# VectorE adds a tile's two weighing sums, keys are transposed for the values, and the time sums move half a tile

### Which function is being tuned?

```python
# signature: dx[t] is the step of the path, levels are running tensors of 8, 64, 512, 4096 numbers
_, sigs = jax.lax.scan(step, init, dx)
h = sigs @ W.T + b                                    # 128 features for each step
# attention
x = layernorm(h)
K = jnp.einsum('bnd,ed->bne', x, Wa)
attn = softmax(jnp.einsum('bqd,bkd->bqk', x, K) + causal_mask)
h = h + x + jnp.einsum('bqk,bkd->bqd', attn, K)
# experts
xt = layernorm(h)
probs = softmax(xt @ router_w.T + router_b)
topk_p, topk_i = top_k(probs, 2)
h = h + sum over the two experts e of topk_p[e] * (gelu(xt @ w1[e].T + b1[e]) @ w2[e].T + b2[e])
```

### Which lines change?

- VectorE adds a tile's two partial sums, and `path_of` multiplies the one sum: one matmul less for each tile.
- The values `kk` are no longer made by matmuls of their own: `kT_of` transposes the keys `kT` in two groups of four and two, and ScalarE copies each group (`kk_copy`).
- `path_of` of tile i-1 moves from between the halves of tile i to behind the second half; ScalarE's copy of it (`h_of`) moves behind the exponentials.
- GpSimd's addition of `hb` and `x1` (`save_h`) moves from position 1 to position 3, and there waits for the first half of that tile.
- VectorE's router probabilities and first choice move from position 2 to position 3.

The new semaphores `summed`, `kk_psum` and `kk_ready` are declared beside the others.

```diff
@@ -511,6 +511,9 @@
                         rows_ready(b - 3)
                         for m in range(2 if b < B + 2 else T):
                             scatter(b - 3, m)
+                    if i == 3 and att:
+                        after(pool, main_done, 2 * T * b + 7 if tok else 0)
+                        save_h(b - 1)
                     if this and s == 0:
                         pool.wait_ge(pk_lo, n + 1)
                         products3(n, 2)
@@ -519,8 +522,6 @@
                         pool.wait_ge(a3_lo, 2 * n + 1)
                         products2(n + 1, 0)
                         products2(n + 1, 1)
-                    if i == 1 and att:
-                        save_h(b - 1)
                     if ahead and s == 2:
                         products3(n + 1, 0)
                         products3(n + 1, 1)
@@ -614,9 +615,13 @@
 
             def k_copy(a):
                 act.wait_ge(k_psum, a + 1)
-                a_.activation(kT[:], psW[:, 0:T * P], ACT.Copy)
-                a_.activation(kk[:, 4:6, :], psW[:, T * P:(T + 2) * P], ACT.Copy)
-                a_.activation(kk[:, 0:4, :], psO[:].rearrange("p (k e) -> p k e", e=D), ACT.Copy).then_inc(k_ready, 1)
+                a_.activation(kT[:], psW[:, 0:T * P], ACT.Copy).then_inc(k_ready, 1)
+
+            def kk_copy(a, h):
+                act.wait_ge(kk_psum, 2 * a + h + 1)
+                ks = (slice(0, 4), slice(4, T))[h]
+                a_.activation(kk[:, ks, :], psO[:, 0:(4, 2)[h] * D].rearrange("p (k e) -> p k e", e=D), ACT.Copy)\
+                    .then_inc(kk_ready, 1)
 
             def exp_of(a, gi):
                 act.wait_ge(negmax_ready, NG * a + gi + 1)
@@ -649,6 +654,10 @@
                         k_copy(a)
                     if i == 3 and fin:
                         x2T_copy(f, 0)
+                    if i == 3 and att:
+                        kk_copy(a, 0)
+                    if i == 4 and att:
+                        kk_copy(a, 1)
                     if prep and s == 0:
                         pk_upper(n, hh)
                     if i >= 4 and att:
@@ -659,8 +668,6 @@
                         norm_of(b - 1, hb[:, a % 2], x1, 0, range(T), x1_ready)
                     if i == 0 and att:
                         h_of(a, T - 1)
-                    if i > 0 and tok:
-                        h_of(b, i - 1)
                     if i == 2 and att:
                         x1T_copy(a)
                     if i == 2 and fin:
@@ -670,6 +677,8 @@
                         exp_of(a, i - 3)
                     if i == 3 and fin:
                         x2T_copy(f, 1)
+                    if i > 0 and tok:
+                        h_of(b, i - 1)
                     if i == 4 and fin:
                         router_exp(f)
 
@@ -823,6 +832,10 @@
                         dve.wait_ge(weighed, n0 + n - 1)
                         ins = d.scalar_tensor_tensor(part, blk, vl, part, ALU.mult, ALU.add)
                     ins.then_inc(weighed, 1)
+                if h == 1:
+                    dve.wait_ge(weighed, n0 + 2 * LH)
+                    d.scalar_tensor_tensor(dyp[:, i % 2, 0, :], dyp[:, i % 2, 0, :], 1.0, dyp[:, i % 2, 1, :],
+                                           ALU.mult, ALU.add).then_inc(summed, 1)
 
             def var_of(b, att, fin):
 
@@ -1001,10 +1014,9 @@
                         attend(a, i - 4)
                     if tok:
                         weigh(b, i, 1)
-                    if i == 2 and 3 <= b:
+                    if i == 3 and 3 <= b:
                         router_probs(b - 3, link)
                         choose(link, 0)
-                    if i == 3 and 3 <= b:
                         choices(link)
                     if i == 4 and 3 <= b:
                         ranks(b - 3)
@@ -1166,11 +1178,10 @@
 
             def path_of(b, i):
 
-                pe.wait_ge(weighed, 2 * LH * (T * b + i + 1))
+                pe.wait_ge(summed, T * b + i + 1)
                 after(pe, h_ready, T * b + i)
                 o = psS[:, 0:P]
                 t_.matmul(o, upto[:], dyp[:, i % 2, 0, :], start=True, stop=False)
-                t_.matmul(o, upto[:], dyp[:, i % 2, 1, :], start=False, stop=False)
                 left, right = (ones[:], bias0[:]) if i == 0 else (last_row[:], hb[:, b % 2, i - 1, :])
                 t_.matmul(o, left, right, start=False, stop=True).then_inc(path_sum, 1)
 
@@ -1183,13 +1194,19 @@
 
             def k_of(a):
                 pe.wait_ge(x1T_ready, a + 1)
-                after(pe, attended, NG * a)
                 t_.matmul(psW[:, 0:512], waT[:], x1T[:, 0:512], start=True, stop=True)
-                t_.matmul(psW[:, 512:768], waT[:], x1T[:, 512:768], start=True, stop=True)
-                for i in range(T):
-                    o = psO[:, i * D:(i + 1) * D] if i < 4 else psW[:, (i + 2) * D:(i + 3) * D]
-                    ins = t_.matmul(o, x1T[:, i * P:(i + 1) * P], waT[:], start=True, stop=True)
+                ins = t_.matmul(psW[:, 512:768], waT[:], x1T[:, 512:768], start=True, stop=True)
                 ins.then_inc(k_psum, 1)
+
+            def kT_of(a, h):
+                if h == 0:
+                    pe.wait_ge(k_ready, a + 1)
+                    after(pe, attended, NG * a)
+                else:
+                    pe.wait_ge(kk_ready, 2 * a + 1)
+                for k in (range(4), range(4, T))[h]:
+                    ins = t_.transpose(psO[:, k % 4 * D:(k % 4 + 1) * D], kT[:, k * P:(k + 1) * P], ident[:])
+                ins.then_inc(kk_psum, 1)
 
             def scores_of(a, gi):
                 if gi == 0:
@@ -1217,7 +1234,9 @@
 
             def pv_of(a, gi):
                 pe.wait_ge(pT_ready, NG * a + gi + 1)
-                if gi > 0:
+                if gi == 0:
+                    pe.wait_ge(kk_ready, 2 * a + 2)
+                else:
                     pe.wait_ge(attended, NG * a + gi)
                 for s, q in enumerate(GROUPS[gi]):
                     for k in range(q + 1):
@@ -1262,8 +1281,6 @@
                         main_of(b, i, 0)
                     if i == 0 and att:
                         path_of(a, T - 1)
-                    if i > 0 and tok:
-                        path_of(b, i - 1)
                     if i == 0 and fin:
                         pv_of(f, 2)
                     if i == 2 and att:
@@ -1272,10 +1289,14 @@
                         pv_of(a, i - 4)
                     if i >= 3 and att:
                         scores_of(a, i - 3)
+                    if i == 3 and att:
+                        kT_of(a, 0)
                     if i == 3 and fin:
                         x2T_of(f, 1)
                     if tok:
                         main_of(b, i, 1)
+                    if i > 0 and tok:
+                        path_of(b, i - 1)
                     if i == 2 and att:
                         k_of(a)
                     if i == 2 and fin:
@@ -1284,6 +1305,8 @@
                         rank_of(b - 3)
                     if i >= 3 and att:
                         pT_of(a, i - 3)
+                    if i == 3 and att:
+                        kT_of(a, 1)
                     if i == 3 and fin:
                         logits_of(f)
```

More of the change, by code:

```diff
@@ L237, in build @@
         pk_hi, pk_lo = sem("pk_hi"), sem("pk_lo")
-        main_done, weighed = sem("main_done"), sem("weighed")
+        main_done, weighed, summed = sem("main_done"), sem("weighed"), sem("summed")
         path_sum, h_ready = sem("path_sum"), sem("h_ready")
@@ L242, in build @@
         h_saved, x1_ready, x1T_psum, x1T_ready = sem("h_saved"), sem("x1_ready"), sem("x1T_psum"), sem("x1T_ready")
-        k_psum, k_ready = sem("k_psum"), sem("k_ready")
+        k_psum, k_ready, kk_psum, kk_ready = sem("k_psum"), sem("k_ready"), sem("kk_psum"), sem("kk_ready")
         scores, negmax_ready, exp_ready = sem("scores"), sem("negmax_ready"), sem("exp_ready")
```

### Where does the old version spend its time?

The page is one execution under the profiler, slowest core; times in us unless marked ns, Lnnn a source line. Parts: engine busy times, 40 slices in busy tenths (PEclk is TensorE's granted clock), DMA queues, the critical chain, the costliest instruction groups (busy, mean ns, idle before and its releaser), DMA issues. The chain is left out here.

```text
span 1617.4 us, 30949 instructions
## 1 busy us (share of the span) xinstructions
PE 1395.7 (86%) x8791; PEld 1226.3 (76%) x8792; DVE 1160.8 (72%) x3417; ACT 620.7 (38%) x1543; POOL 956.5 (59%) x836
## 2 busy tenths in 40 slices
PE   0599999999999999999998999650998998898980
PEld 0488888888888888888887888540997888888880
DVE  3776778988988988989989986443665665565650
ACT  2123333323323323324323333320675665565650
POOL 2653434764764764764755752325676777777774
PEclk9999999999999999999999999865899999999995
DMA  7631221231222222322323210513344444444442
GB/s 207 190 80 43 74 65 49 83 88 48 86 76 58 88 64 69 89 57 74 91 53 78 81 41 20 160 30 104 54 73 59 66 66 61 62 66 63 66 61 26
DMA packets 115409, 119.99 MB, mean 74 GB/s; under 512 B 15758, under 2 KB 106091, under 8 KB 115179
## 3 DMA queue, kind: packets, MB, share of 16 engines
q1 hardware_dynamic: 74554, 84.50, 19.4%
q0 software_dynamic: 37664, 27.29, 11.9%
q10 hardware_dynamic: 3088, 6.98, 1.3%
HBM read 80.14 MB, written 38.58 MB: 73 GB/s over the span
## 5 line engine op out<-in xcount | busy, mean ns | idle before, releaser
L553 POOL DMA_INDIRECT out<-yr,destu x218 | 347.3, 1593 | 136.9 <-issue 68.8
L1159 PE MATMUL psM<-w4h,a3l 128*128 128x512 f32 x768 | 315.0, 410 | 47.2 <-DVE a3l L807 47.2
L1159 PE MATMUL psM<-w4h,a3h 128*128 128x512 f32 x768 | 301.2, 392 | 0.0
L1159 PE MATMUL psM<-w4l,a3h 128*128 128x512 f32 x768 | 300.0, 391 | 0.0
L493 POOL DMA_INDIRECT sorted_x<-xrow,posu x192 | 215.8, 1124 | 56.9 <-issue 54.4
L479 POOL TENSOR_TENSOR p<-c,vk 128x384 f32<-128x384 f32 x128 | 132.3, 1033 | 173.4 <-DVE pk L789 104.2
L1159 PEld LDWEIGHTS psM<-w4h,a3l 128*128 128x128 f32 x768 | 145.1, 189 | 72.9 <-issue 47.6
L1323 PE MATMUL psM<-xTh,a3l 128*128 128x256 f32 x436 | 135.5, 311 | 43.7 <-DVE xTl L1080 41.9
L824 DVE SCALAR_TENSOR_TENSOR dyp<-psM,v_all,dyp 128x128 f32<-128x128 f32 x576 | 165.3, 343 | 8.3 <-PE psM L1164 7.2
L708 ACT ACTIVATE hTc<-psM,biasc 128x256 f32<-128x256 f32 x436 | 170.2, 478 | 0.0
L1159 PEld LDWEIGHTS psM<-w4h,a3h 128*128 128x128 f32 x768 | 144.5, 188 | 32.4
(11 more groups left out here) (228 smaller groups left out, 3050.8 us busy)
## 6 DMA issues: line engine op xcount, KB each, us to landing
vk<-path_rows SPq DMA_DIRECT2D x64, 384.0 KB, 5.3
xg<-sorted_x SPq DMA_DIRECT2D x112, 132.0 KB
w_all<-w SPq DMA_DIRECT2D x2, 4096.0 KB, 15.9
vj<-path_rows SPq DMA_DIRECT2D x32, 192.0 KB
b1i<-path_rows SPq DMA_DIRECT2D x64, 96.0 KB
g1i<-path_rows SPq DMA_DIRECT2D x64, 96.0 KB
a1i<-path_rows SPq DMA_DIRECT2D x64, 96.0 KB
out<-h SPq DMA_DIRECT2D x16, 320.0 KB
```

What stands on the lines that cost most here:

```text
L553: g.indirect_dma_start(out=out, out_offset=bass.IndirectOffsetOnAxis(ap=destu[:, k, s:s + 1], axis=0), in_=yr[:, k, s * D:(s + 1) * D], in ...
L1159: t_.matmul(o, left, right[:, q, cols], start=first, stop=False)
```

### What were the times without the change?

| | before |
|---|---|
| time, median of 3 (us) | 1619.77 |
| profiled execution: its own time (us) | 1619.65 |
| its span (us) | 1617.4 |
| TensorE matmul busy | 1395.7 us, 86% |
| VectorE busy | 1160.8 us, 72% |
| GpSimd busy | 956.5 us, 59% |
| ScalarE busy | 620.7 us, 38% |

### What happened to the run time?

New time over old: 0.9843, so faster.

The changed kernel takes 1594.63 us (median of four runs, 1591.99 to 1595.43), against 1619.18 us for the kernel before: a ratio of 0.9843 (95% interval 0.9826 to 0.9860), 24.6 us less. The forecast was 1580 us, in a range from 1564 to 1602.

What follows compares the result with a forecast made beforehand. The prediction took TensorE to pace the sequence pipeline, with VectorE close behind. From 1619.8 us it took 52 us for what leaves TensorE's queue and added 13 us of returned waiting: about 1580 us, range 1564 to 1602.

Steps and rivals of the forecast that it cites:

- TensorE's queue sets the pass: Sequence pipeline: TensorE, busy 79.06 of 80 us, sets the pace, so what leaves its queue shortens the pass until VectorE takes over.
- the moved time sums find their input ready: TensorE's time sum, half a tile later: its input should lie ready, ending a wait for VectorE of 1.2 us a sequence.
- VectorE's wait for scores would shrink: VectorE in the pipeline: its 3 us wait a sequence shrinks when the time sum no longer stands ahead of the scores.
- what leaves TensorE: TensorE's queue, per sequence: 1.4 us for six time-sum matmuls, 0.7 us for six fewer value instructions, 1.2 us of waiting.
- the full sum: Sequence pipeline: 3.3 us saved a sequence, about 52 us over 16 sequences, if nothing else comes to wait.
- the price of VectorE's addition: VectorE, one addition per tile: estimated from the weighing steps at 0.3 us each, 1.8 us a sequence.
- how much waiting returns, and where: Most likely where the transposes of x1 await VectorE's scaling: 0.8 us a sequence, 13 us in all, taken off the gain.
- it went where GpSimd waits anyway: GpSimd's moved addition: goes where GpSimd waits for VectorE anyway; no term for it in the sum.

### Why was the prediction right in direction and 15 us too low?

**The main cause.** In the kernel before, TensorE sets the pace of the sequence pipeline, and once a sequence it waited for VectorE at a tile's time sum (the matmuls of `path_of`), 1.2 us on average: one of the 13 waits between 200 and 1000 us was 4.2 us long, the others 0.6 to 1.3. Moving that sum behind the next half tile ended the wait. The move alone, put into the kernel before, took it from 1619 to 1603 us, 16 of the 24.6 us. The other parts without VectorE's addition brought it to 1595.5 us. VectorE's addition with the matmul that it saves brought nothing more: 1594.6 us. Undoing the move alone, with the rest of the change kept, cost 60 us: TensorE then waited 57.7 us for the held additions between 200 and 1000 us, and ran a part of the time at the lower clock.

**Right:** that TensorE's queue sets the pass. With the two waits named below taken away (the addition reading one operand from PSUM, and a third buffer for the normalised rows), TensorE was busy for all of the 880 us from 100 to 980, and the kernel took 1569.5 us, 49.6 us less than before. Right too, that the moved time sums find their input ready (no wait at all, where the move was made alone), and that VectorE's wait for scores would shrink (39.1 to 17.2 us, and to 29.0 with the move alone).

**About as large as forecast, by an estimate: what leaves TensorE.** The forecast summed six matmuls of 0.23 us, six instructions fewer for the values and 1.2 us of waiting to 3.3 us a sequence. With both waits away a pass took 58.85 us in place of 61.4, 2.6 us less. But in that run alone the 14 matmuls of a half tile took 3.12 us in place of 3.06. Over the twelve halves of a pass that is 0.7 us, and with it the 2.6 us come to the 3.3 us. This is an estimate: why those matmuls were slower is not shown, and the matmul and the values were not run apart. The wait was: moved alone, the time sums shortened a pass in the middle by 0.8 us, less than the mean of 1.2, which the one long wait raises. The held addition and the returned wait below are what kept the change from the full sum: its pass is 60.7 us.

**Wrong: the price of VectorE's addition.** The forecast estimated 0.3 us from the weighing steps, 1.8 us a sequence. The addition takes 0.291 us when nothing holds it, but 1.275 us on average (122.4 us of busy time in 96). The weighing steps read one operand from PSUM; the addition reads both from SBUF. Of the 96 additions, 90 begin during a tensor operation of GpSimd and end 0.14 to 0.18 us after one such operation. With one operand taken from PSUM, all 96 took 290 to 294 ns and the kernel 1583.25 us: the hold costs 11 us. It costs them through TensorE's wait at the time sum (12.3 us, and 0.3 with the operand in PSUM) and not by filling VectorE: with the addition undone, VectorE's busy time fell by 90 us and the kernel's time stayed.

The Trainium skill has this rule under "SBUF — State Buffer", section "Who interferes with whom": an instruction of VectorE with two inputs in SBUF contends with a GpSimd instruction that reads SBUF, and one with at most one such input, outside the two-port performance modes, does not. The trace agrees on both sides, with 1.275 us on average for the first kind and 0.292 us for the second. The same page of the Trainium skill says under "Terms" that the pair of SBUF ports for which the two engines arbitrate is held for the full instruction; here the wait lasts through several, 2.91 us for three GpSimd instructions in a row, and the measurement decides.

The warning stood in the profile of before: the same router operation on 96 columns took 955 ns in the 24 places where GpSimd ran a tensor operation, and 259 ns in the one where it did not. VectorE's subtraction `a3l<-a,a3h` showed it more strongly: 4.24 us or more in eleven of 52 rows, where the median was 0.94.

**Wrong: how much waiting returns, and where.** The forecast took off 0.8 us a sequence, at the transposes of x1. There TensorE waited once between 200 and 1000 us, for 2.5 us. What returned is 23 us in the 13 sequences between 200 and 1000 us, 1.7 us each, in two other places. One is the time sum of a sequence's last tile (12.3 us): the change leaves it between the halves, and the addition before it is held for 2.17 us. The other is the transposes of x2 (10.3 us). They wait for ScalarE's second normalisation, which waits until the scatters of two sequences back have left its buffer. In the kernel before, that normalisation ended about when the values' matmuls began (614.65 and 614.76 us in one sequence), and these stood just ahead of the transposes on TensorE. With the time sums moved alone it ended about 1 us after they began (547.90 and 546.94), and the transposes still did not wait. So with the values' matmuls gone about 1 us of waiting shows there, and part of what they freed seems to have been freed in front of a wait; the values alone were not run. A third buffer for those rows, added to the addition that reads PSUM, took the kernel from 1583 to 1569.5 us.

**Wrong in part: GpSimd's addition.** That it went where GpSimd waits anyway was taken as making no difference. Put back at its old position alone, it cost 6.7 us (1601.3 us): VectorE's addition there was then held for 4.7 us in place of 2.9, and TensorE waited 27.8 us at the time sums in place of 12.3 there and 10.3 at the transposes of x2. In the kernel before, this addition of GpSimd stood beside the eleven long rows of `a3l<-a,a3h`; the changed kernel has none longer than 0.95 us. That relief for VectorE was not in the forecast either.

**Not in the sum:** the stretch between the pipeline and the expert slots became 3.9 us shorter. From the last block's start to the first slot it was 109.8 us before, 105.9 after, and 109.1 with the time sums moved alone. It stayed at 104.6 to 106.6 us when VectorE's addition, the place of GpSimd's addition or the moved time sums were undone one at a time, each read from one execution. So none of these three was needed for it; the values and VectorE's routing were not run apart.

### What carries over to other kernels?

Before work is handed to VectorE, look where its operands lie and what GpSimd runs beside it. Take the price from an operation whose operands lie in the same places, and look at its shortest and its longest rows, not at its mean alone. An addition that takes one operand from PSUM, in the block just read, cost 0.29 us where the same addition from SBUF cost 1.28. On the engine that sets the pace, move the reader of a late result behind work that is ready, and then look for the next wait in its queue: here one of about 1 us a pass stood behind the first, and taking it away, with the addition read from PSUM, was worth 14 us.

### What did the runs show of the hardware?

A held operation of VectorE did not get in between GpSimd's tensor operations that follow one another: it waited through three of them (2.9 us) and, in the run with GpSimd's addition put back, through four (4.7 us), and ended about 0.15 us after the last. GpSimd's indirect DMAs hardly did so: in the changed kernel, from 200 to 1000 us, 24 steps of VectorE's normalisation with both inputs in SBUF (`nw<-nw`, 12 columns), begun during one, took 170 to 172 ns, as they do alone. One such step of the kernel before, begun 0.5 us before the DMA's end, took 4.47 us, until GpSimd's four tensor operations behind that DMA were done; what held it at its start is open.

TensorE's granted clock fell from 1.00 to 0.50, from the upper to the lower of its levels (2.4 and 1.2 GHz), for 3.4 us at or just behind single waits: at the end of the 4.2 us in the kernel before, behind the 2.5 us at the transposes of x1 in the changed kernel, and behind waits of 3.3 us with the time sums put back. Behind the waits of about 1 us that the changed kernel has in each pass it stayed at 1.00.
